# Attention and FFN on one core: TensorE's passes in another order, PV on two column tiles

### Which function is being tuned?

```python
def proj(W, b):
    y = jnp.einsum('nse,fe->nsf', x, W) + b
    return y.reshape(n, s, h, d).transpose(0, 2, 1, 3)
Q, K, V = proj(Wq, bq), proj(Wk, bk), proj(Wv, bv)
scores = jnp.einsum('nqhd,nkhd->nhqk', Q, K) * scale
attn = jax.nn.softmax(scores, axis=-1)
out = jnp.einsum('nhql,nlhd->nqhd', attn, V).reshape(n, s, e)
out = jnp.einsum('nse,fe->nsf', out, Wo) + bo
x = layernorm(x + out)
# FFN, on tokens mixed with the token before them
xr = mu_r * x + (1 - mu_r) * x_prev
xk = mu_k * x + (1 - mu_k) * x_prev
r = sigmoid(xr @ W_r)
out = r * (square(relu(xk @ W_k)) @ W_v)
x = layernorm(x + out)
```

### Which lines change?

Passes over the scores and PV, which were cut in two halves with other products between them, are each done whole. PV takes the full 128 keys in one matmul: `vp` has 34 columns, for either half of the keys 16 of V and one of ones, with zeros in the other half's partitions; 64 matmuls of 128x64 with 34 columns take the place of 128 of 64x64 with 17. The output projection stands ahead of PV, and the second FFN product of a slice is issued in two halves around the turn of the maxima. VectorE takes the projected output before the attention, ScalarE normalises ahead of the FFN's evictions, and GpSimd adds the bias one step earlier. TensorE's waits that another wait contains are left out. In the first steps the value projection goes ahead of the row scores and the turn of the maxima into the next step; the transfers of V are issued in two halves around that of the maxima. The last step and the drain are written out on every engine, with the last attention in parts of `s_ps` that are free by then.

```diff
-        vp = [sb(f"vp{i}", [P, HALF, 2, WIDE]) for i in range(2)]
+        vp = [sb(f"vp{i}", [P, HALF, 2, SIDES * WIDE]) for i in range(2)]
-        inv_sum = sb("inv_sum", [P, GROUPS])
+        inv_sum = sb("inv_sum", [P, SIDES, HALF])
...
             def value(a):
-                pe.wait_ge(kk_taken, between(a - 4))
-                pe.wait_ge(q_taken, 2 * (a + 1))
+                if a < 5:
+                    pe.wait_ge(q_taken, 2 * (a + 1))
+                else:
+                    pe.wait_ge(kk_taken, a - 4)
...
-            def weigh(a, part):
+            def weigh(a):
                 pe.wait_ge(v_loaded[a % 2], (a // 2 + 1) * N_V)
                 pe.wait_ge(exp_done, a + 1)
-                for u in range(part * HALF // 2, (part + 1) * HALF // 2):
-                    for side in range(SIDES):
-                        keys = slice(side * SIDE, (side + 1) * SIDE)
-                        for b in range(2):
-                            first = side * 512 + u * 2 * D
-                            mm = nc.tensor.matmul(s_ps[b * SIDE:(b + 1) * SIDE, first:first + WIDE],
-                                                  probs[keys, u % TILES, u // TILES * 2 + b, :], vp[a % 2][keys, u, b, :],
-                                                  start=True, stop=True)
-                if part:
-                    mm.then_inc(weighed, 1)
+                for u in range(HALF):
+                    for b in range(2):
+                        first = u * SIDE
+                        mm = nc.tensor.matmul(s_ps[b * SIDE:(b + 1) * SIDE, first:first + SIDES * WIDE],
+                                              probs[:, u % TILES, u // TILES * 2 + b, :], vp[a % 2][:, u, b, :],
+                                              start=True, stop=True)
+                mm.then_inc(weighed, 1)
...
             def feed_key(n):
                 pe.wait_ge(mix_ready, 8 * n + 4)
-                pe.wait_ge(q_taken, 2 * between(n + 6))
-                pe.wait_ge(v_taken, between(n + 5))
-                pe.wait_ge(kk_taken, n)
+                if n + 6 > SLICES:
+                    pe.wait_ge(kk_taken, n)
...
-            def feed_value(n):
-                pe.wait_ge(kact_ready, n + 1)
-                pe.wait_ge(r_taken, n + 1)
-                rows_by(bank_b, k_act, "wvv", vv_ready)
+            def feed_value(n, half):
+                if half == 0:
+                    pe.wait_ge(kact_ready, n + 1)
+                    pe.wait_ge(r_taken, n + 1)
+                rows_by(bank_b, k_act, "wvv", vv_ready, (half,))
...
-            for t in range(-2, LAST):
+            for t in range(-2, FULL):
...
-                if attends:
-                    score_columns(c, 0)
+                if 1 <= t <= 3:
+                    turn_maxima(c)
                 if finishes:
...
                     turn_attention(o)
                 if attends:
-                    score_columns(c, 1)
+                    score_columns(c)
                 if projects:
                     key(p)
+                if finishes:
+                    project_o(o)
                 if attends:
                     if c == 0:
                         pe.wait_ge(tables, N_TABLES)
-                    weigh(c, 0)
-                if finishes:
-                    project_o(o)
-                if attends:
-                    weigh(c, 1)
+                    weigh(c)
+                if p == 0:
+                    pe.wait_ge(wv_loaded, N_WV_DMAS * DMA)
+                if 0 <= t < 3:
+                    value(p)
                 if feeds:
                     feed_key(n)
-                if ranks:
-                    score_rows(r, 0)
-                if feeds:
                     feed_gate(n)
                 if ranks:
-                    score_rows(r, 1)
-                if projects:
-                    if p == 0:
-                        pe.wait_ge(wv_loaded, N_WV_DMAS * DMA)
+                    score_rows(r)
+                if projects and not 0 <= t < 3:
                     value(p)
-                if ranks:
+                if feeds:
+                    feed_value(n, 0)
+                if ranks and not 0 <= t < 3:
                     turn_maxima(r)
                 if feeds:
-                    feed_value(n)
+                    feed_value(n, 1)
+            a, n = SLICES - 1, SLICES - 4
+            turn_x1(a - 2)
+            turn_attention(a - 1)
+            score_columns(a)
+            project_o(a - 1)
+            weigh(a)
+            feed_key(n)
+            turn_attention(a, s_first)
+            turn_x1(a - 1)
+            project_o(a, s_second)
+            feed_gate(n)
+            feed_value(n, 0)
+            feed_value(n, 1)
+            feed_key(n + 1)
+            turn_x1(a)
+            feed_gate(n + 1)
+            feed_value(n + 1, 0)
+            feed_value(n + 1, 1)
+            for m in (n + 2, n + 3):
+                feed_key(m)
+                feed_gate(m)
+                feed_value(m, 0)
+                feed_value(m, 1)
...
-            def mix(n):
+            def mix(n, i, dst):
...
+            def mix_key(n):
                 dve.wait_ge(diff_ready, n + 1)
                 dve.wait_ge(kk_ready, n)
+                mix(n, 1, xk)
+
+            def mix_gate(n):
                 dve.wait_ge(r_ready, n)
-                x1t = x1t_of(FEED[n])
-                for i, dst in ((1, xk), (0, xr)):
...
+                mix(n, 0, xr)
...
             for i in range(2):
-                nc.vector.memset(vp[i][:, :, :, D:WIDE], 1.0).then_inc(tables, 1)
+                nc.vector.memset(vp[i][:, :, :, :], 0.0).then_inc(cleared, 1)
+                dve.wait_ge(cleared, i + 1)
+                for side in range(SIDES):
+                    own = vp[i][side * SIDE:(side + 1) * SIDE, :, :, side * WIDE + D:(side + 1) * WIDE]
+                    nc.vector.memset(own, 1.0).then_inc(tables, 1)
```

More of the change, by code:

```diff
@@ L35 @@
 DMA = 16
-LAST = SLICES + 4
+FULL = SLICES - 1
 def between(n):
@@ L152, in build @@
         N_V = TOK * DMA
-        N_TABLES = 3
+        N_TABLES = 1 + 2 * SIDES
         block = ctx.enter_context(nc.Block())
@@ L182, in load_x, with load_v @@
                              ).then_inc(x_loaded[a % 2], DMA)
-            def load_v(a):
+            def load_v(a, sides=range(SIDES)):
                 if a >= 2:
                     sp.wait_ge(weighed, a - 1)
+                if a < 2:
+                    sp.wait_ge(cleared, a + 1)
                 sp.wait_ge(v_stored, (a + 1) * DMA)
[L188 to L193, removed]
+                for side in sides:
+                    for own in range(TOK_SIDE):
+                        t, first = side * TOK_SIDE + own, own * GROUPS + side * HALF
+                        sp.dma_start(vp[a % 2][t * HEADS:(t + 1) * HEADS, :, :, side * WIDE:side * WIDE + D].rearrange("h u b d -> h (u b) d"),
+                                     v_dram[a][first:first + HALF, :, :].rearrange("u b (h d) -> h (u b) d", d=D)
+                                     ).then_inc(v_loaded[a % 2], DMA)
             def load_rows(a):
@@ L251, in _ @@
                     spread(p, 0, q_taken)
+                if t < 3:
+                    if t != -1:
+                        spread(p, 1, k_taken)
+                        store_v(p)
+                    if 0 <= r:
+                        load_v(t + 1, (0,))
+                        spread_maxima(r)
+                        load_v(t + 1, (1,))
+                    if t == -1:
+                        spread(p, 1, k_taken)
+                        store_v(p)
+                    continue
                 if 0 <= t - 4:
@@ L261, in _ @@
                     store_v(p)
+            load_rows(SLICES - 1)
+            for n in range(SLICES - 5, SLICES):
+                store_y(n)
             for i in range(2):
@@ L266, in _, with rows_by @@
         def _(pe):
-            def rows_by(dst, lhs, name, ready):
-                for i in range(2):
+            def rows_by(dst, lhs, name, ready, halves=range(2)):
+                for i in halves:
                     for c in range(ECH):
@@ L271, in rows_by @@
                                               start=(c == 0), stop=(c == ECH - 1))
-                mm.then_inc(ready, 1)
+                if halves[-1] == 1:
+                    mm.then_inc(ready, 1)
             def columns_by(dst, rhs, cols_of, ready):
@@ L302, in key, with scores @@
             def key(a):
-                pe.wait_ge(k_taken, 2 * a)
-                pe.wait_ge(vv_taken, between(a - 5))
+                if a < 6:
+                    pe.wait_ge(k_taken, 2 * a)
+                else:
+                    pe.wait_ge(vv_taken, a - 5)
                 columns_by(bank_b, xt[a % 2], of_wqk(1), k_ready)
             def value(a):
-                pe.wait_ge(kk_taken, between(a - 4))
-                pe.wait_ge(q_taken, 2 * (a + 1))
+                if a < 5:
+                    pe.wait_ge(q_taken, 2 * (a + 1))
+                else:
```

(167 more changed lines are left out.)

22 lines of the change are left out of this document (9 added, 13 removed).

### What did one profiled run look like?

One profiled execution on the slowest core, in us unless ns is written; L12 is line 12 of the kernel. 1 busy time (PEld: TensorE's weight loads), 2 busy tenths in 40 slices (PEclk: granted clock), 3 DMA queues, 4 the chain that ended last, 5 costly groups with the idle time before them and its releaser, 6 DMA issues.

```text
span 733.0 us, 32676 instructions
## 1 busy us (share of the span) xinstructions
PE 661.6 (90%) x14368; PEld 533.5 (73%) x14368; DVE 398.0 (54%) x876; ACT 263.5 (36%) x482; POOL 266.7 (36%) x395
## 2 busy tenths in 40 slices
PE   4688899999999999999999999999999999987854
PEld 3567677778777777778777777787777777765643
DVE  2334565565665665555656655555656655653541
ACT  1233333344344433343444333443444333423321
POOL 0002233344434433344344433444344333442431
PEclk9999999999999999999999999999999999997886
DMA  7544444344444444344444444444344443431001
GB/s 219 133 94 96 91 85 87 73 99 102 98 92 84 102 97 86 74 102 96 99 83 96 101 93 79 85 101 100 90 85 103 96 85 73 89 61 32 15 15 30
DMA packets 199597, 64.52 MB, mean 88 GB/s; under 512 B 144160, under 2 KB 186656, under 8 KB 199456
## 3 DMA queue, kind: packets, MB, share of 16 engines
q1 hardware_dynamic: 199136, 61.39, 38.8%
q10 hardware_dynamic: 320, 1.05, 0.6%
HBM read 27.27 MB, written 16.78 MB: 60 GB/s over the span
## 4 chain that ended last, share of the span: by engine, by line
PE 70%; DVE 10%; ACT 8%; issue 5%; SPq 2%; DMA 2%; POOL 1%; ACTq 0%; POOLq 0%; DVEq 0%
PE bank_b L270 15%; PE bank_a L277 15%; PE s_ps L319 15%; PE s_ps L350 10%; PE bank_c L270 9%; DVE maxima L542 9%; ACT probs L451 7%; PE bank_c L290 4%; DMA qp<-max_t 1%; PE bank_d L334 1%; DMA bv_row<-bv 1%; PE bank_a L270 1%; SPq L211 1%; PE bank_b L277 1%; SPq L191 1%
## 5 line engine op out<-in xcount | busy, mean ns | idle before, releaser
L542 DVE TENSOR_REDUCE maxima<-s_ps 128x32 f32<-128x2048 f32 x32 | 73.3, 2292 | 77.8 <-PE s_ps L319 77.7
L647 POOL TENSOR_TENSOR xb<-xrow,bo_row 128x512 f32<-128x512 f32 x32 | 95.2, 2976 | 36.8 <-DMA xrow<-x_tok 36.8
L681 POOL TENSOR_TENSOR k_act<-k_relu 128x512 f32<-128x512 f32 x32 | 33.3, 1039 | 176.9 <-ACT k_relu L476 176.9
L549 DVE RECIPROCAL inv_sum<-s_ps 128x16 f32<-128x16 f32 x64 | 16.1, 252 | 149.0 <-PE s_ps L350 149.0
L350 PEld LDWEIGHTS s_ps<-vp,probs 64*64 64x64 f32 x4096 | 68.3, 136 | 31.7 <-issue 31.5
L350 PE MATMUL s_ps<-vp,probs 64*64 64x17 f32 x4096 | 73.9, 209 | 9.2 <-ACT probs L451 4.5
L451 ACT ACTIVATE probs<-s_ps 128x2048 f32<-128x2048 f32 x32 | 60.3, 1884 | 52.9 <-PE s_ps L319 52.9
L277 PE MATMUL bank_a<-xk,wkk_sb 128*128 128x256 f32 x256 | 67.1, 407 | 7.0 <-DVE xk L580 7.0
L277 PE MATMUL bank_a<-xt,wqk_by_parity 128*128 128x256 f32 x256 | 62.7, 389 | 11.5 <-DVE b_col L613 9.2
L319 PEld LDWEIGHTS s_ps<-kp,qp 32*64 32x64 f32 x4096 | 50.8, 131 | 26.8 <-issue 26.7
L270 PE MATMUL bank_c<-wo_sb,attn_t 128*128 128x256 f32 x256 | 68.9, 415 | 0.7 <-ACT attn_t L457 0.7
(11 more groups left out here) (63 smaller groups left out, 963.0 us busy)
## 6 DMA issues: line engine op xcount, KB each, us to landing
xt<-x_t SPq DMA_DIRECT2D x32, 256.0 KB, 3.2
q_raw<-full SPq DMA_DIRECT2D x128, 64.0 KB
k_raw<-full SPq DMA_DIRECT2D x128, 64.0 KB, 3.0
v_dram<-v_sb SPq DMA_DIRECT2D x32, 256.0 KB
vp<-v_dram SPq DMA_DIRECT2D x256, 32.0 KB, 2.8
xrow<-x_tok SPq DMA_DIRECT2D x32, 256.0 KB
y_out<-y SPq DMA_DIRECT2D x32, 256.0 KB
qp<-max_t SPq DMA_DIRECT2D x64, 8.0 KB
```

The source lines that it names most:

```text
L542: nc.vector.tensor_reduce(maxima[:, :, :], s_ps[:, :].rearrange("p (i g n) -> p i g n", i=TILES, g=IN_TILE), AX.X, ALU.max).then_inc(max_d ...
L549: nc.vector.reciprocal(inv_sum[:, cols], pv[:, :, D]).then_inc(inv_done, 1)
L647: nc.gpsimd.tensor_tensor(xb[:, :, :], xrow[a % 2][:, :, :], bias, ALU.add).then_inc(xb_ready, 1)
L681: nc.gpsimd.tensor_tensor(k_act[:, :, :], k_relu[:, :, :], k_relu[:, :, :], ALU.mult).then_inc(kact_ready, 1)
```

### How long did it take before?

| what | before |
|---|---|
| time, median of 3 runs | 733.81 us (730.7 to 736.53) |
| time of the profiled execution | 734.8 us |
| its span | 733.0 us |
| TensorE busy, matmuls | 661.6 us (90%) |
| TensorE weight loads | 533.5 us (73%) |
| VectorE, ScalarE, GpSimd busy | 398.0, 263.5, 266.7 us |
| TensorE busy in 500 to 600 us | 96.70 of 100 us |
| TensorE busy in 650 to 733 us, granted clock | 56.64 of 83 us, 0.79 |
| TensorE waiting for the maxima (L542) | 16.0 us in 30 waits |

### Did it help?

The kernel now needs 10.6% less time.

The kernel went from 733.95 us (730.7 to 736.53) to 655.94 us (654.92 to 657.68), medians of 4 runs each: a ratio of 0.8942, 95% interval 0.8901 to 0.8982. The forecast was 700 us in a range of 677 to 724; the direction was right, the gain was more than twice what was forecast.

A forecast was written before the change was run, and what follows sets the result against it. TensorE was taken to bound the kernel where the change acts. From 734 us, 17 for two waits, 3 for PV and 14 for the end came off: 700 us, range 677 to 724.

The forecast's parts named there:

- The two waits: TensorE idle before the turn of the maxima (0.46 us) and before PV (about 0.15 us): both vanish, about 17 us.
- PV on two column tiles: PV as 64 matmuls with twice the columns, 32 rounds as before: 0.1 us a step off, unsure by 0.8.
- The rival that I feared: PV's two column tiles don't overlap: 4.2 instead of 2.1 us a step, about 770 us; slower by over 1%: 0.08.
- The left-out waits: TensorE's waits dropped by the change were long satisfied, so dropping them gives nearly nothing.
- The end: Last steps written out, mixing done ahead: FFN slices 7 us apart instead of 10.6, four times, about 14 us off.
- The start: The first steps of the kernel: taken as even, no gain or loss.

### Why was the prediction right in direction and too small?

The main cause of the gain, its largest single part, is that TensorE's passes on small tiles (scores on 32x64, and PV, the product of the probabilities with V, on 128x64) are no longer cut by products on the full array. A full step, the pipeline's work for one slice, fell from 20.59 to 18.70 us, and 1.04 of these 1.89 us are the price of going between the full array and small tiles six times more: with the three passes (column scores, PV, row scores) cut in two again and nothing else changed, the step went back up from 18.70 to 19.74 us and the kernel from 655.94 to 685.56 us. Over 26 full steps that is 27.0 us (26 x 1.04). Half products interleaved with other full-array products cost nothing (654.77 us), and TensorE's nine waits put back left the step at 18.70 us. Where the tile size changes, the weight load, which otherwise runs 0.2 us ahead of its matmul, begins together with it; that this is the whole of the price is not shown. Of the 77.2 us between the two profiled spans (733.0 and 655.8), these cuts are 27.0, two idle times in the step 22.1, stops and slower stretches in mid-pass about 4, the two steps ahead of the last 6.6, and the last step with the drain 20.4 us; the start took 2.8 us back.

**The step that failed.** The forecast summed "734 - 17 - 3 - 14 = 700" and had no term for the regrouping: it took the passes done whole as the same work moved, worth only what idle time they hide. The missing term is 27 us in the full steps. The profile before showed it already: a full-array product of the same size (eight entries of 128x256) took 1.92 us between passes on small tiles, 1.81 us at the end of the run beside its like, and 1.73 us between its like at the start. I read the first two rows and used only their idle times.

**The two waits, forecast at 0.6 us a step and 17 us in all,** are TensorE's idle times ahead of the transposition of the maxima (0.46 us) and ahead of PV, for the exponential (0.15 us). The mechanism was right: both are gone. The size was a little low. With the passes cut again, which restores the number of tile changes, the step is 19.74 us against 20.59, which leaves 0.85 us a step for the waits, 22.1 us over 26 steps. The rows bear that out, start to start. The value projection ahead of the maxima took 2.46 us (410.00 to 412.46) and takes 1.83 us now: 0.63 us for an idle time of 0.46. The key projection ahead of PV took 2.14 us (398.30 to 400.44), where other products between passes on small tiles took 1.92: 0.22 us for an idle time of 0.15. A pass that follows at once overlaps the end of the one before, so an idle time costs more than it shows.

**PV on two column tiles, forecast at 0.1 us a step and 3 us less.** PV did become 0.11 us shorter (2 x 1.05 to 1.99 us), but the agreement is luck: it comes from PV no longer being cut and not from the tiles. PV takes 1.99 us on two tiles of 128x64 and 1.99 us on four of 64x64, once it is a single pass; a round is now two matmuls with twice the columns instead of four, and takes the same time. The rival that I feared, +67 us if column tiles did not overlap, did not come about. But in the changed kernel the column tiles are worth 13.5 us (with PV put back on four tiles alone it took 669.39 instead of 655.94 us), by a way that I had not seen: with 4096 fewer entries of matmuls and weight loads, TensorE hardly stops in the middle of a pass any more. The stops come behind 16 KB transfers of the instruction queue; that they are waits for instructions is read from the trace, and no run isolates it. The pace of the entries fits: one every 20.8 ns on four tiles (898 in a step of 18.70 us), 22.9 ns in the kernel before (898 in 20.59) and 24.3 ns in the changed one (770 in 18.70), and their 26 full steps exceed 26 usual ones by 14.1, 4.6 and 0.7 us. Of the 53.0 us that the 26 full steps gained, 27.0 and 22.1 are told of here, and the 4 us left over are this last difference, of the kernel before to the changed one; its longest stop in mid-pass, 0.57 us idle, ends at 327.00 us. As 4 is much less than 13.5, the new form of PV seems to keep the faster order from losing part of its gain again, rather than to have made the gain; PV's new form in the old order was not run.

**The left-out waits, forecast at nearly nothing:** waits of TensorE on semaphores that another wait contains. In the usual step they are nothing. Nine a step put back, alone, cost 5.8 us (661.7 us), most of it in three stops in mid-pass that also begin behind 16 KB transfers; the program has 186 more instructions with them, and no more matmuls. What links these to the stops is not settled; the pace of the entries does not explain them.

**The end, forecast at 14 us.** It gave 20.4 us from the first row of the last step on (66.61 to 46.19 us). I had expected the FFN slices of the last steps 7 us apart, where they had been 10.6; behind the first two, 9.4 us apart (617.28 to 626.71), they are 6.6 and 6.2 us apart:

```profile
626.71 1.89 PE L296 MATMUL bank_a<-xk,wkk_sb 128*128 128x256 f32 x8
...
633.34 1.89 PE L296 MATMUL bank_a<-xk,wkk_sb 128*128 128x256 f32 x8
...
639.54 1.89 PE L296 MATMUL bank_a<-xk,wkk_sb 128*128 128x256 f32 x8
```

The mechanism was right: the two waits for VectorE's mixing, 7.0 us together, are gone. What I had left out is the clock. From 666.39 us on in the kernel before, TensorE was busy 42.68 of 66.61 us, and the granted clock was 0.78 of full speed on average, a mixture of its two levels of 2.4 and 1.2 GHz; four products took 3.4 to 3.7 us from start to start instead of 1.7 to 1.9, about 7 us more in all. In the kernel after, TensorE was busy 32.01 of 46.19 us, the average was 0.94, and no product of this stretch was slow. The two steps ahead of the last gave a further 6.6 us, which the forecast had counted as two of its steps at 0.6 us.

**The start, forecast as even,** became 2.8 us longer. The transposition of the maxima, moved into the next step, leaves less work over the transfer behind it: the scores wait for that transfer four times in the start, 10.4 us in all, where they waited three times and 5.3 us (of 5.8 us in the whole run). Part of this came back, as their waits for VectorE's attention fell from 4.7 to 0.4 us.

```profile
PE s_ps L342 <- DMA qp<-max_t: 10.4, 4, 4.3
```

### What carries over to other kernels?

Where passes on the full array and on small tiles alternate, count the changes of tile size as a cost of their own, here 0.17 us each, and group passes of one size before looking for waits to hide. A pass's price is read from the same operation beside different neighbours, start to start, in the profile that is there already. When the matmul queue is full to the last tenth, the number of instructions may matter even where it doesn't change a pass (here 4096 entries more came with 13.5 us): look for idle time named "issue" in mid-pass.

### What was not expected of the hardware?

- Cutting a product on the full array with another one, with another weight and another bank, is free (0.86 us for each inner half, 1.73 us whole).
- Four 64x64 tiles with 17 columns and two 128x64 tiles with 34 columns take the same time for the same PV: 1.99 us.
- GpSimd's bias addition of 128x512 took 2976 ns on average before and 1269 ns after, with the same operands. Before, it ran while VectorE regrouped queries and keys (GpSimd from 419.05 to 422.38 us, VectorE's copies from 419.23 to 421.25); after, it starts behind the squaring, away from those copies. In the chain of work that ended last, GpSimd has 1% before and after, and what slowed it was not tried.
